# A four-network transformer on eight cores: rounding of context keys placed in a normalisation's wait, context values computed one layer earlier, first weights from a second queue

### Which function is being tuned?

```python
# x: (8, 112, 256), ctx: (8, 375, 256), 16 heads of 16; per core one batch item
x = L0(x)   # causal self attention -> norm -> cross attention on ctx -> norm -> 8-expert top-2 MoE -> norm
# L1, quantised attentions:
h1 = _ln(x, ln1_g, ln1_b); x = _attn(h1, h1,      a1_wq, a1_wk, a1_wv, a1_wo, a1_bo, ...) + x
h2 = _ln(x, ln2_g, ln2_b); x = _attn(h2, context, a2_wq, a2_wk, a2_wv, a2_wo, a2_bo, ...) + x
h3 = _ln(x, ln3_g, ln3_b); x = geglu(h3) + x
# _attn: q, k, v projections; each rounded to 8 bits, clip(round(t / delta) + 128, 0, 255);
#        softmax(q k^T * scale), rounded likewise; times v; output projection
x = L2(x, ctx)  # 16 heads of 64, causal, keys and values from normalised ctx
x = L3(x, ctx)  # causal self attention, cross attention on ctx, GELU feed-forward
```

### What was edited?

Four things change. (1) The first key and query weights are loaded from ScalarE's queue instead of SyncE's; the half-precision identity is loaded later; small tables are computed ahead of the first key projection. (2) A normalisation is split into "ln" (statistics) and "lnx" (scaling), and steps can be put between them. The clipping and rounding of the quantised cross attention's context keys and values leave "kce"/"vce" and become steps "kcq"/"vcq" of their own: the keys' go between ln and lnx of L0LN and of L1A1, one of the values' between those of L1A2. (3) The value projections of L1A2 move from the gap of L1A2 into the fills of L1A1, and two of their roundings into L1A1's tail. (4) The beats at the tail of an attention stay in L0CA and L3CA only. Hunks that only rename the steps or move a semaphore count are left out.

```diff
@@ -134,11 +134,11 @@
 }
 
 
-def attention_steps(L, gap=(), after=(), fill=()):
+def attention_steps(L, gap=(), after=(), fill=(), window=(), beside=()):
 
 
     fill = list(fill)
-    out = ([("ln", L)] if L.pre else []) + list(gap)
+    out = ([("ln", L)] + list(window) + [("lnx", L)] if L.pre else []) + list(gap)
     if L in OPEN:
         out.append(("beat", L, 2))
     out += [("trx", L, 0), ("trx", L, 1), ("xb", L)]
...
@@ -175,15 +175,19 @@
                 out.append((kind, L) + ((int(word[len(kind):]),) if len(kind) < len(word) else ()))
             out += fill.pop(0) if fill else []
     out += [x for f in fill for x in f]
-    if L.cross or L.wide:
-        return out + [("beat", L, 3), ("fin", L, 1), ("tro", L, 1), ("beat", L, 2), ("wo", L)]
-    return out + [("wh", L), ("fin", L, 1), ("tro", L, 1), ("beat", L, 2), ("wo", L)]
+    last = [("fin", L, 1), ("tro", L, 1), ("wo", L)]
+    if L in (L0CA, L3CA):
+        last[2:2] = [("beat", L, 2)]
+        last[0:0] = [("beat", L, 3)]
+    for at, step in reversed(list(enumerate(beside))):
+        last.insert(at + 1, step)
+    return out + ([] if L.cross or L.wide else [("wh", L)]) + last
 
 
 def hidden_steps(L, gap=(), after=(), fill=()):
 
     fill = list(fill)
-    out = [("ln", L)] + list(gap)
+    out = [("ln", L), ("lnx", L)] + list(gap)
     if L in OPEN:
         out.append(("beat", L, 9))
     out += [("trx", L, 0), ("trx", L, 1), ("xb", L)]
...
@@ -230,14 +234,18 @@
     k3, v3 = context(L3CA)
     k2 = [[("k2", L2AT, mt), ("k2e", L2AT, mt)] for mt in range(8)]
     v2 = [[("v2", L2AT, h), ("v2e", L2AT, h)] for h in range(4)]
-    out = attention_steps(L0SA, after=[("cols", None)], fill=[[("tables", None)] + k0[0], k0[1], v0[0]])
+    out = attention_steps(L0SA, after=[("cols", None), ("tables", None)], fill=[k0[0], k0[1], v0[0]])
     out += attention_steps(L0CA, gap=[v0[1][0], v0[2][0]], after=[v0[1][1], v0[2][1]])
-    out += [("bt", ROUTE), ("ln", ROUTE), ("beat", ROUTE, 9), ("trx", ROUTE, 0), ("trx", ROUTE, 1), ("beat", ROUTE, 2), ("xb", ROUTE)] + [("ws", None, 0, g) for g in range(NG)] + [("rt1", ROUTE), ("tab", None, "gelu")]
+    out += [("bt", ROUTE), ("ln", ROUTE), ("lnx", ROUTE), ("beat", ROUTE, 9), ("trx", ROUTE, 0), ("trx", ROUTE, 1), ("beat", ROUTE, 2), ("xb", ROUTE)] + [("ws", None, 0, g) for g in range(NG)] + [("rt1", ROUTE), ("tab", None, "gelu")]
     beside = {2: [("rt2", ROUTE)], 3: [("rt3", ROUTE), ("cl", L2AT)], 5: [("cln", L2AT)], 6: [("ctr", L2AT, 0)], 7: [("ctr", L2AT, 1)]}
     out += expert_steps(beside)
-    out += [("tab", None, "exp"), ("ln", L0LN)] + k1[0] + k1[1] + k2[0] + k2[1] 
-    out += attention_steps(L1A1, gap=k2[2] + k2[3] + [v2[0][0]], after=[v2[0][1]])
-    out += attention_steps(L1A2, gap=v1[0] + v1[1] + [v1[2][0]], after=[v1[2][1]])
+    kq = [("kcq", L1A2, mt) for mt in range(KT)]
+    vq = [("vcq", L1A2, c) for c in range(C)]
+    out += [("tab", None, "exp"), ("ln", L0LN)] + k1[0] + k1[1] + [kq[0], ("lnx", L0LN)] + k2[0] + k2[1]
+    out += attention_steps(L1A1, window=[kq[1]], gap=k2[2] + k2[3] + [v2[0][0]], after=[v2[0][1]],
+                           fill=[[v1[0][0], v1[1][0]], [v1[2][0]], [v1[0][1], v1[1][1]]], beside=[vq[0], vq[1]])
+    out.insert(out.index(("wo", L1A1)), v1[2][1])
+    out += attention_steps(L1A2, window=[vq[2]])
     out += [("tab", None, "gelu")]
     out += hidden_steps(L1FF, gap=k2[4] + k2[5] + [v2[2][0]], after=[v2[2][1]], fill=[v2[1], v2[3], k3[0], [], k3[1]])
     out += [("tab", None, "exp")]
...
@@ -268,7 +276,7 @@
 
         self.part = self.order(lambda k, L: k == "v2e" or k in ("ve", "kce", "vce") and not L.quant or k == "q" and L.cross and not L.quant)
 
-        self.int = self.order(lambda k, L: k in ("q", "k", "ve", "kce", "vce") and bool(L.quant))
+        self.int = self.order(lambda k, L: k in ("q", "k", "ve", "kcq", "vcq") and bool(L.quant))
         self.raw_mask = self.order(lambda k, L: k == "k" and bool(L.quant))
         self.masked_q = self.order(lambda k, L: k == "qm")
         self.summed = self.order(lambda k, L: k == "rc")
...
@@ -541,12 +553,9 @@
 
                 sp.dma_start(x[:], t["x"]).then_inc(s["x_in"], 16)
                 sp.dma_start(ident[:], t["ident"]).then_inc(s["ident_in"], 16)
-                load(sp, L0_ATTN[1])
                 sp.dma_start(cols[:], t["cols"]).then_inc(s["cols_in"], 16)
-                load(sp, L0_ATTN[0])
                 sp.dma_start(ident16[:], t["ident16"]).then_inc(s["half_in"], 16)
                 sp.dma_start(causal16[:], t["causal16"]).then_inc(s["half_in"], 16)
-                sp.dma_start(identh[:], t["identh"]).then_inc(s["half_in"], 16)
                 load(sp, L0_ATTN[2])
                 sp.dma_start(cT[:], t["ctxT"].rearrange("(k p) m -> p k m", p=128)).then_inc(s["ctx_in"], 16)
                 load(sp, L0_ATTN[4])
...
@@ -562,6 +571,7 @@
                 sp.dma_start(rb_row[:], t["L0_xattn_router_b"].rearrange("(o e) -> o e", o=1).to_broadcast([T, E])
                              ).then_inc(s["route_in"], 16)
                 sp.dma_start(eb2[:], t["L0_xattn_e_b2"]).then_inc(s["route_in"], 16)
+                sp.dma_start(identh[:], t["identh"]).then_inc(s["route_in"], 16)
                 for i in range(2):
                     sp.dma_start(b1[:, i], t["e_b1T"].rearrange("p e m -> p (e m)")).then_inc(s["route_in"], 16)
                 for e in range(SLOTS + 1):
...
@@ -808,12 +818,14 @@
                         pe.transpose(to[0:E, 0:T], comb[:], ident[0:T, 0:T]).then_inc(s["ring_full"], 1)
                     elif kind == "rt3":
                         wait_emptied(pe, ("rt2", L.name))
-                        pe.wait_ge(s["route_in"], 80)
+                        pe.wait_ge(s["route_in"], 96)
                         pe.matmul(to[0:T, 0:D], cbT, eb2[:], start=True, stop=True).then_inc(s["ring_full"], 1)
 
             @block.scalar
             def _(act):
 
+                for name in (L0_ATTN[1], L0_ATTN[0]):
+                    load(act, name)
                 act.wait_ge(s["pad_done"], 1)
                 act.activation(touched[:], neghalf[:], ACT.Exp)
                 for st in steps:
...
@@ -1052,26 +1064,28 @@
                     elif kind in ("ln", "cl"):
 
                         i, slot = plan.norm[key], kind == "cl"
-                        src, dst = (ctok, ctok) if slot else (x, xn)
+                        src = ctok if slot else x
                         if slot:
                             dve.wait_ge(s["ctok_in"], 16)
                         else:
                             wait_x(dve, L)
                         link(dve.bn_stats(stats[:, slot, :], src[:]))
                         link(dve.bn_aggr(mv[:, slot, :], stats[:, slot, :]))
-                        r = nrm[:, slot, :]
-                        dve.tensor_scalar(r[:, 0:1], mv[:, slot, 1:2], EPS, None, ALU.add).then_inc(s["stat_done"], 1)
+                        dve.tensor_scalar(nrm[:, slot, 0:1], mv[:, slot, 1:2], EPS, None, ALU.add).then_inc(s["stat_done"], 1)
                         if slot:
                             continue
                         if L is L0LN:
 
                             dve.wait_ge(s["rows_in"], 16)
                             link(dve.scalar_tensor_tensor(xn[:], src[:], mv[:, slot, 0:1], row(L.pre[0]), ALU.subtract, ALU.mult))
-                        dve.wait_ge(s["rstd_done"], i + 1)
+                    elif kind == "lnx":
+
+                        dve.wait_ge(s["rstd_done"], plan.norm["ln", L.name] + 1)
                         if L is L0LN:
-                            dve.scalar_tensor_tensor(x[:], xn[:], r[:, 1:2], row(L.pre[1]), ALU.mult, ALU.add).then_inc(s["xn_done"], 1)
+                            dve.scalar_tensor_tensor(x[:], xn[:], nrm[:, 0, 1:2], row(L.pre[1]), ALU.mult, ALU.add
+                                                     ).then_inc(s["xn_done"], 1)
                         else:
-                            dve.tensor_scalar(dst[:], src[:], mv[:, slot, 0:1], r[:, 1:2], ALU.subtract, ALU.mult
+                            dve.tensor_scalar(xn[:], x[:], mv[:, 0, 0:1], nrm[:, 0, 1:2], ALU.subtract, ALU.mult
                                               ).then_inc(s["xn_done"], 1)
                     elif kind == "cln":
 
...
@@ -1089,7 +1103,9 @@
                         else:
                             ins = dve.tensor_copy(dst, frm[:, 0:T])
                         ins.then_inc(ring_mark(key), 1)
-                    elif kind in ("q", "k", "ve", "kce", "vce") and L.quant:
+                    elif kind in ("kce", "vce") and L.quant:
+                        pass
+                    elif kind in ("q", "k", "ve", "kcq", "vcq") and L.quant:
 
                         ringkey, p, n, which = quant_source(st)
                         r = raw[0:p, raw_slot(key), 0:n]
```

More of the change, by code:

```diff
@@ L510, in raw_slot, with rounded @@
         def raw_slot(key):
-            return plan.int[key] % 2
+            return plan.int[rounded(key)] % 2
+        def rounded(key):
```

(27 more changed lines are left out.)

### Where does the old version spend its time?

One profiled execution on the slowest core, in us unless ns is written; L12 is line 12 of the kernel. 1 busy time (PEld: TensorE's weight loads), 2 busy tenths in 40 slices (PEclk: granted clock), 3 DMA queues, 4 the chain that ended last, 5 costly groups with the idle time before them and its releaser, 6 DMA issues.

```text
span 289.5 us, 5317 instructions; the slowest of 8 cores (286.6 to 289.5 us)
## 1 busy us (share of the span) xinstructions
PE 241.9 (84%) x1831; PEld 198.6 (69%) x1831; DVE 180.3 (62%) x469; ACT 138.8 (48%) x405; POOL 27.2 (9%) x68
## 2 busy tenths in 40 slices
PE   2997699875999999995486699899888797889886
PEld 1765478745999999974264388678776555568765
DVE  2555579767377866757747996433454465689630
ACT  2281178625244445554911899223472064178712
POOL 0002200020000000011201442000100100100010
PEclk9998779998699999999559555699999998899999
DMA  6999999964078999999000000000000000000000
GB/s 141 212 212 301 303 305 310 310 229 165 0 248 264 273 324 333 272 328 333 27 0 1 0 5 0 0 3 0 0 2 0 0 2 1 2 1 2 2 0 16
DMA packets 23033, 35.67 MB, mean 123 GB/s; under 512 B 1960, under 2 KB 19568, under 8 KB 22384
## 3 DMA queue, kind: packets, MB, share of 16 engines
q1 hardware_dynamic: 23008, 35.35, 40.5%
HBM read 35.23 MB, written 0.11 MB: 122 GB/s over the span
## 4 chain that ended last, share of the span: by engine, by line
PE 56%; DVE 17%; ACT 12%; issue 10%; POOL 3%; DMA 2%; SPq 1%; ACTq 0%; POOLq 0%; DVEq 0%
PE ring L781 9%; PE turned L704 8%; PE attn_out L792 7%; PE ring L622 7%; ACT P L897 7%; PE ring L760 4%; PE ring L681 4%; PE attn_out L767 2%; PE turned L598 2%; PE attn_out L740 2%; ACT P_turned L918 2%; DVE negm L1191 2%; DVE P_turned L1218 2%; POOL nrm L998 2%; DVE keys_self L1137 2%
## 5 line engine op out<-in xcount | busy, mean ns | idle before, releaser
L704 PE MATMUL turned<-ident,P 112*125 112x112 f32 (+1 forms) x208 | 42.1, 325 | 5.6 <-ACT P L907 2.8
L704 PEld LDWEIGHTS turned<-ident,P 112*125 112x125 f32 (+1 forms) x208 | 33.4, 208 | 15.3 <-DVE P_turned L1218 5.3
L897 ACT ACTIVATE P<-ring,negm 112x112 f32<-112x112 f32 (+1 forms) x80 | 34.7, 447 | 16.8 <-DVE negm L1191 16.1
L1191 DVE TENSOR_REDUCE negm<-ring 112x1 f32<-112x375 f32 (+1 forms) x44 | 24.5, 561 | 10.5 <-PE ring L689 5.4
L1218 DVE TENSOR_TENSOR P_turned<-turned,P_turned 125x336 f16<-125x336 f32 (+1 forms) x44 | 23.4, 532 | 7.6 <-ACT P_turned L918 7.6
L681 PE MATMUL ring<-keys_context_plain,keys_self 128*112 128x375 f16 x96 | 23.0, 357 | 3.1 <-DVE keys_self L1137 2.5
L781 PEld LDWEIGHTS ring<-hT,late_w 128*128 128x128 f32 x192 | 24.8, 202 | 0.2
L998 POOL TENSOR_TENSOR nrm<-nrm,neghalf 112x1 f32<-112x1 f32 x11 | 6.2, 568 | 196.8 <-DVE nrm L1063 196.8
L781 PE MATMUL ring<-hT,late_w 128*128 128x112 f32 x192 | 24.5, 284 | 0.0
L918 ACT ACTIVATE P_turned<-turned 125x336 f16<-125x336 f32 (+1 forms) x44 | 21.0, 478 | 2.6 <-PE turned L704 2.5
L897 ACT ACTIVATE P<-ring,negm,dmul 112x112 f32<-112x112 f32 (+1 forms) x32 | 17.7, 564 | 7.0 <-POOL negm L1006 7.0
(11 more groups left out here) (184 smaller groups left out, 487.6 us busy)
## 6 DMA issues: line engine op xcount, KB each, us to landing
late_w<-in_L_xattn_e_w_dram SPq DMA_DIRECT2D x12, 1024.0 KB, 13.3
ff_w<-in_L_xattn_e_w_dram SPq DMA_DIRECT2D x2, 1024.0 KB, 14.9
attn_w<-in_L_xattn_e_w_dram SPq DMA_DIRECT2D x2, 1024.0 KB, 7.9
late_w<-in_L_xattn_wkv_dram SPq DMA_DIRECT2D x1, 2048.0 KB, 12.1
ff_w<-in_L_xattn_ff_w_dram SPq DMA_DIRECT2D x1, 2048.0 KB, 11.4
rows<-in_rows_dram SPq DMA_DIRECT2D x1, 1680.0 KB, 17.3
ff_w<-in_L_xattn_ff_w_dram SPq DMA_DIRECT2D x1, 1024.0 KB, 16.2
attn_w<-in_L_xattn_wq_dram SPq DMA_DIRECT2D x1, 1024.0 KB, 12.6
```

Source lines behind the costliest of these rows:

```text
L704: last = pe.transpose(TP[j % 2][0:w, i * T:(i + 1) * T], P[0:T, j % NP, i * w:(i + 1) * w], ident[0:T, 0:T])
L897: last = act.activation(P[0:T, j % NP, cs], frm[0:T, cs], ACT.Exp, bias=negm[:, j % 4, i:i + 1], scale=scale, accum_out=sums[:, parity(L), ...
L1191: dve.tensor_reduce(negm[:, j % 4, 0:L.per], src, AX.X, ALU.max, negate=True).then_inc(s["max_done"], 1)
```

### How long did it take before?

| | before |
|---|---|
| median of 3 | 292.22 us |
| the profiled execution | 291.35 us, span 289.5 us on its slowest core (cores 286.6 to 289.5) |
| TensorE busy (PE) | 241.9 us, 84% |
| VectorE busy (DVE) | 180.3 us, 62% |
| ScalarE busy (ACT) | 138.8 us, 48% |
| POOL busy | 27.2 us, 9% |
| chain that ended last | PE 56%, DVE 17%, ACT 12%, issue 10%, POOL 3%, DMA 2% |
| "beat" matmuls (L598) | 61, 16.6 us busy, 385 ns mean |

### What happened to the run time?

Faster: a run takes 0.73% less time than it did.

| | before | after |
|---|---|---|
| median | 292.09 us (14 runs) | 290.19 us (14 runs) |
| ratio | 1 | 0.9927, 95% interval 0.990 to 0.9955 |
| span of the slowest core in the profiled execution | 289.5 us | 288.3 us |
| spans of the eight cores | 286.6 to 289.5 us | 284.2 to 288.3 us |
| TensorE busy | 241.9 us | 240.2 us |

The ratio puts the kernel at 0.9927 x 292.09 = 290.0 us: 2.1 us faster, with an interval of 1.3 to 2.9 us.

A forecast was written before the change was run, and what follows sets the result against it. The prediction took the kernel as a serial chain of layers, with TensorE, VectorE and ScalarE taking turns in ending waits. Terms: -1.7 - 0.8 - 0.9 + 1.6 + 0.4 - 1.0 = -2.4 us, giving 289.8 us, range 287.3 to 292.2 us.

The forecast's parts named there:

- Start: First projections wait for weights; issued first on ScalarE's queue these land 0.9 and 1.7 us sooner, moving later work up 1.7 us.
- Key rounding: Third normalisation: clipping and rounding both key blocks inside POOL's two waits of about 0.6 us is mostly hidden, 0.8 us gained.
- Value projections: Context values: 0.9 us gained in cross attention, 1.6 us lost in the preceding tail, 0.4 us lost to low clock.
- Warming matmuls: Attention tails: five layers lose them and gain 0.2 us each, 1.0 us together.
- The strongest way to the other side: Value matmuls at low clock cost 4 us in self attention's tail, later layers 2 us: 293.8 us; chance of slower 0.14.

### Why was the prediction right, and where its steps missed?

The forecast was 289.8 us with a range of 287.3 to 292.2 us; the kernel takes 290.2 us, 2.1 us less than before by the ratio. The direction and size were right. Of the four groups of terms only the one on key rounding was found as it was priced, and only in its own stretch. The start brought less than forecast, the value projections cost less, and these two errors cancelled in part; the warming matmuls gave the forecast total by another way than the one forecast. That the sum came out within 0.4 us is therefore in part luck.

**The main cause.** The gain has two halves. The first is work moved out of the way on VectorE and in the first loads: the kernel before with loads, small tables and key rounding as changed, and nothing else, took 291.02 us against 291.81 us beside it (ratio 0.9962), 1.1 us less. The second is the removal of warming matmuls from the tails of attentions: the changed kernel with them put back took 290.43 us (ratio 0.9964, 0.9944 to 0.9983, against 0.9927, 0.990 to 0.9955), so taking them out is worth 1.1 us there, though the two intervals overlap a little; in the variant without the moved value projections it is worth 1.3 us (0.9962, 0.994 to 0.9984, against 0.9916, 0.9896 to 0.9937). The second half is there only on top of the first: out of the kernel before, taken alone, the warming matmuls made it slower (ratio 1.0065). The moved value projections, the largest part of the edit, brought nothing that the times show: with them put back the kernel took 289.14 us (ratio 0.9916), if anything less, and with the warming matmuls in both the ratios are 0.9964 and 0.9962.

**Start, forecast 1.7 us: mis-sized, and not from the loads alone.** The step that failed was that weights issued first on the second queue land sooner and move all the rest up by as much. They were issued 0.9 and 1.4 us sooner, where 0.9 and 1.7 us had been forecast for their landing, and TensorE no longer waited for them, but the identity matrix landed later: the transposes that need it start at 4.13 to 5.42 us over the cores instead of 3.07 to 4.86 us, and at 3.17 to 4.57 us with the two loads back in their old places. The first key projection started no earlier (5.91 us, mean of the cores, in both kernels), the first scores 0.65 us earlier, and the first layer shrank by 1.0 us, from 27.06 to 26.06 us. Most of this was also to be had by another line of the edit: the small tables computed ahead of the first key projection shorten the layer to 26.38 us alone, because ScalarE had waited 0.94 us for them at 18.79 us. The forecast gave that line no term. With only the loads undone the kernel took 290.15 us (ratio 0.9924), and with only the tables undone 289.74 us (ratio 0.9927): neither alone is missed in the time. The Trainium skill, page "DMA: Bandwidth & Descriptors", section "Issuing engines are not separate DMA queues", says that DMAs of all issuing engines share the same 16 DMA engines and interleave, so that a second queue saves only issue time. By that rule the trace agrees: the two loads were issued at 0.72 and 1.22 us instead of 1.65 and 2.62 us, and the identity paid for it.

**Key rounding, forecast 0.8 us: right in its stretch.** The stretch from one normalisation's statistics to the next went from 3.45 to 2.60 us on every core, as both blocks are now clipped and rounded while VectorE waits for POOL. How much of it reaches the time depends on the rest, as told below.

**Value projections, forecast 0.9 us gained against 1.6 and 0.4 us lost: the loss in the tail was mis-sized.** The step was that three blocks don't fit into TensorE's 1.29 us wait and cost 1.6 us. They take 4.7 us there, far more than the wait, and the layer grew by 0.1 us only. Two things were left out. The wait of 1.29 us was not the only one: with the projections in the tail TensorE's waits there are 1.8 us shorter in all. And the granted clock, which was 0.50 in that tail before (147 to 151 us on one core), rose under the projections: over the layer from 0.71 or 0.72 to 0.85 or 0.86 on all cores, the third block took 1.11 us and not half of the first two's 3.55 us, and the transposes behind it 0.55 us instead of 0.97 us. That saves an estimated 2.6 us of the 4.7 us, worked out from the durations of the same matmuls with and without the projections. Behind it the clock was missing, as forecast: over the cross attention it was 0.50 instead of 0.60 on one core. That layer still shrank by 0.58 us, near the 0.5 us that the forecast's gain of 0.9 and loss of 0.4 us leave. The Trainium skill, page "TensorE: Matmul & The Clock Gate", section "Part 1: The HAM clock gate (the "warmup" mystery)", says that half speed is the default state and activity releases it. By that rule the trace agrees with a rise inside the value blocks and with none in the same tail without them (all transposes at 0.97 us).

**Warming matmuls, forecast 1.0 us as 0.2 us in each of five layers: the total came out, the step did not.** Out of the kernel before, taken alone, they gave 0.56 us in L2's attention (23.02 to 22.45 us), where three of them stood ahead of a transpose that VectorE had already released, 0.16 us in L1's cross attention, and nothing in the self attentions of L0, L1 and L3. L1's feed-forward behind them grew from 18.75 to 19.14 us, and the whole kernel was 1.9 us slower. The forecast left that price out: with warming matmuls in L1's tails and the key rounding hidden, the feed-forward took 18.55 us on every core; in the changed kernel it took 18.56 to 19.39 us on seven cores and 21.26 us on the eighth, the slowest of that execution, where TensorE stayed at the low clock for longer (0.81 over the layer). The other gain came from a place that the forecast didn't name: in the changed kernel with the warming matmuls back, L3's self and cross attention took 50.64 us instead of 49.30 us, in the variant without the moved value projections 50.19 us instead of 49.24 us. Why L3 is sensitive to them there, and was not in the kernel before (49.60 us with them, 49.47 us without), stays open.

**The terms do not add.** Each was priced by itself, but the time is that of the slowest of eight cores, which is mostly one with a low granted clock. With the warming matmuls out and the key rounding still on the chain, 26% of the core executions (kernel before, warming matmuls out) and 19% (changed kernel, rounding out) ran at a mean clock below 0.88, and those kernels took 293.31 us (ratio 1.0065) and 291.73 us (ratio 1.0003). In the changed kernel none did, and of those of its variants that keep both parts 1 in 120. The key rounding alone took 0.6 us off the mean span and nothing off the time (ratio 0.9996). A core falls behind in stretches that the edit doesn't touch, too: in the kernel before with the warming matmuls out, a core at 0.876 took 289.4 us and one at 0.904 285.2 us, and 2.75 us of the difference lay in the router and experts (64.44 us at 0.95 against 61.69 us at 1.00). Why these edits change the share of such cores wasn't found; it stays open.

The strongest way to the other side was 4 us lost in the tail and 2 us to the low clock. The first did not come, as the tail's waits and the rise of the clock paid for the projections (0.1 us). The second came on one core of the changed kernel's profiled execution, whose feed-forward was 2.7 us longer than the shortest, and not in the mean.

### What carries over to other kernels?

Work that waits for nothing belongs into a short wait of its engine, here VectorE's wait for POOL: that gain was exact and the same on every core, though alone it did not shorten the time of the slowest core. Filler matmuls must be weighed at each place: ahead of a transpose that is already released they cost their full time (0.56 us in L2's attention), and ahead of a layer that starts with dense matmuls they can buy the clock (with the key rounding hidden, L1's feed-forward took 18.55 us on every core with them and up to 21.26 us without). With several cores, judge a part by the slowest core over many executions, and try it in both settings: alone, the removal of the warming matmuls changed its sign and the hidden key rounding brought nothing in the time.

### What did the runs show of the hardware?

- Loading TensorE more can be free at the half clock: 4.7 us of projections lengthened a layer by 0.1 us, as the granted clock over it rose from 0.72 to 0.85 and TensorE's waits in the tail shrank from 3.1 to 1.3 us.
- Cores that run one program differ in their mean granted clock by several hundredths in one execution, and their spans follow: 285.2 us at 0.904 and 289.4 us at 0.876. Taking the warming matmuls out of five tails of the kernel before moved the share of cores below 0.88 from under 1% to 26%, and moving two roundings in the changed kernel, under 1 us on every core, from none to 19%.
- The same stretch of the program takes one of a few lengths, by the clock that the core was granted in it: router and experts 61.7 us at 1.00, 63.0 to 63.4 us at 0.97, 64.4 to 64.6 us at 0.95 on the sixteen cores of the kernels before and after.
- Two weight loads issued 0.9 and 1.4 us earlier on a second queue delayed a small load issued at the same time (1.18 us) on the first: its user started at 4.13 to 5.42 us instead of 3.07 to 4.86 us, and at 3.17 to 4.57 us with the two loads back.
